# The decay matrix of a Mamba-2 block from one running sum per tile, spread by one-column selectors, in place of masked products made on GpSimd

## Chip, core and metric

The kernel runs on one core of a Trainium2 chip. The metric is the device time of one execution in microseconds (us): the median over several runs, beside the time of the one execution that was profiled.

## What is computed

The input `u` has 4 sequences of 1024 tokens by 512. One block is a Mamba-2 mixer (16 heads of 64 channels, a state of 128, chunked scan), a residual and a layer norm; then a gated feed-forward layer with ternary weights, a residual and a second layer norm. The part that the change touches is the chunked scan; the reference works in chunks of 64 tokens, and the kernel does the same sums in chunks of 128:

```
dA_cs = cumsum(dt * A)                      # within a chunk, per head
diff  = dA_cs[i] - dA_cs[j]
L     = exp(where(j <= i, diff, -inf))      # decay from token j to token i
M     = CB * L * dt
y_diag = einsum(M, x)
states = einsum(exp(dA_cs[last] - dA_cs) * dt, B, x)
y_off  = einsum(C, prev_state, exp(dA_cs))
```

For one chunk, L is one 128 x 128 matrix for each of the 16 heads: four PSUM banks of 128 x 512, four heads to a bank, with the source token j on the partitions and the target token i along the row.

## The kernel before

The 4096 tokens are 8 tiles (t = 0 to 7) of 512, each of four chunks (q = 4t to 4t + 3). `whole_plan()` writes one list of stages by hand, and each of the five engine programs walks that list in order and issues its own part of each stage. So the list is the order of every engine's queue, and a wait in an engine's program holds everything behind it on that engine. Semaphores carry the waits (`p_` for TensorE, `a_` for ScalarE, `v_` for VectorE, `g_` for GpSimd).

A tile goes through three stretches:

- **The mixer's projection** (`mixer_step`): per 128 channels a matmul group (`xbc`, L557), the convolution's taps on VectorE (L1068), tanh and silu, and a transpose (`turn`, L584). Within it the step sizes are made: `dt_chain` is a chain of small VectorE operations that ends in `a16`, and `decays` (L592, L790, L1090) makes three tables of exponentials with matmuls against triangles. From tile 1 on, these steps alternate with the feed-forward stages of the tile before (`up`, `hid`, `down`: L676, L845, L1180, L1186, L854, L1190, L685). In each feed-forward step VectorE's L1190 needs ScalarE's L854, which needs VectorE's L1186.
- **The chunks** (`phase2`): for each chunk the decay matrix (`L`), the state's output and its update (`ystate`, `nstate`), the product with x (`y`), the gate (L1144, L1148), the row's mean square (`rms`), the scaled row's transposes (`turny`, L648), and the output projection (`out`, L658). The last four `down` stages of the feed-forward layer of the tile before, each with a second norm (`stats`, `store`), are spread over the chunks. The chain from `y` to `turny` is VectorE L1144 and L1148 for each half, ScalarE L818, GpSimd L1315 and L1317, ScalarE L820, TensorE L648. While it runs, TensorE works on `cb`, `z` and one `down`.
- **The first steps of the next tile**, begun in the chunks: in the first chunk VectorE takes the largest absolute value of the next tile's input (L906), and GpSimd reduces it over the partitions (`umax`, L1211).

The decay matrix before the change: for each chunk GpSimd makes four masked products (stage `mask`, L1279, two halves of the heads with a high and a low 16-bit part each): row i of `am` holds a token's log decay where k <= i and zero elsewhere. TensorE multiplies each bank twice by a strict triangle (L614, two matmuls of 512 columns), which sums the log decays from j + 1 to i and leaves zero above the diagonal. ScalarE takes one exponential per bank (L808), and VectorE multiplies the bank by the masked CB (L1120). `mask` for chunk q + 1 stands in two places of the list: its first half behind `skip` of chunk q and its second half behind `cb` and `z` of q + 1. In the first chunk the first half stands ahead of the second norm's three small operations (`row_scale`, L1221, L1223, L1225) and of `umax`.

GpSimd's cross-partition reduction (L1211, L1260) and its ordinary operations need different code; the program has a load of code ahead of the reduction and another behind it.

Tile 0 is different: in its chunks the feed-forward weights are loaded, scaled and made ternary (`fabs` L741 on ScalarE, `fscale` L1260, `fquant` L1031 and L1033 on VectorE), and ahead of them W_out's scale is reduced over the partitions (`oscale`: L892, L1211). Eight PSUM banks are handed out in two rings of four.

Of the kernel before, what the change touches and what calls it, by code (L numbers as in the profile page):

```python
# [5 lines left out]
ALU = mybir.AluOpType  # L6
# [10 lines left out]
A_GAIN = 256.0  # L17
A_FLOOR = -60000.0
# [35 lines left out]
def build(nc, u, uT, W_inT, conv_w, conv_b, dt_bias, A_log, Dp, norm_w, W_outT, W_upT, W_gateT, W_downT, out):  # L54
# [24 lines left out]
    DT_OPS = 21  # L79
# [4 lines left out]
    with ExitStack() as ctx:  # L84
        def sb(name, shape, dt=F32):
            return ctx.enter_context(nc.sbuf_tensor(name, shape, dt))
# [7 lines left out]
        ones = sb("ones", [P, P])  # L94
        tri_le16 = sb("tri_le16", [P, P], F16)
        tri_gt16 = sb("tri_gt16", [P, P], F16)
# [26 lines left out]
        a16 = sb("a16", [P, 2, NC * H], F16)  # L123
# [3 lines left out]
        CBm = sb("CBm", [P, P])  # L127
# [4 lines left out]
        def cut(start, shape, dt=F32):  # L132
# [22 lines left out]
        am, at = cut(at, [4, DI], F16)  # L155
        xs, at = cut(at, [DI])
        yd, at = cut(at, [DI])
        assert at <= mixer_end
# [27 lines left out]
        p_cb, p_z, p_L, p_ys, p_ns = sem("p_cb"), sem("p_z"), sem("p_L"), sem("p_ys"), sem("p_ns")  # L186
# [3 lines left out]
        a_dte, a_dec, a_z, a_L = sem("a_dte"), sem("a_dec"), sem("a_z"), sem("a_L")  # L190
# [5 lines left out]
        v_halo, v_tap, v_silu, v_dt, v_dldt = sem("v_halo"), sem("v_tap"), sem("v_silu"), sem("v_dt"), sem("v_dldt")  # L196
# [8 lines left out]
        g_wsc, g_fresh, g_mask, g_xs, g_yd, g_sd, g_skip = (  # L205
            sem("g_wsc"), sem("g_fresh"), sem("g_mask"), sem("g_xs"), sem("g_yd"), sem("g_sd"), sem("g_skip"))
# [12 lines left out]
        def mixer_step(t, n):  # L219
# [13 lines left out]
            if n == 9:  # L233
                out.append(("decays", t))
# [41 lines left out]
        def phase2(t, ffn_t, ffn_rest, early, filler):  # L276
# [6 lines left out]
            for c in range(NC):  # L283
# [3 lines left out]
                if not last:  # L287
                    out.append(("mask", q + 1, 0))
# [43 lines left out]
        def whole_plan():  # L332
# [6 lines left out]
            plan += [("mask", 0, 0), ("mask", 0, 1), ("xs", 0)]  # L339
# [4 lines left out]
            for t in range(1, NT):  # L344
# [5 lines left out]
                plan += [("mask", NC * t, 0), ("mask", NC * t, 1), ("xs", NC * t)]  # L350
# [14 lines left out]
        def fills(stage):  # L365

            kind, i = stage[0], stage[1:]
            if kind in ("xbc", "turn", "decays", "cb", "z", "y"):
                return [((kind, *i), 0)]
# [16 lines left out]
        def emptied(key):  # L386
# [6 lines left out]
            if kind == "turn":  # L393
                return a_turn, turned(*i)
            if kind == "decays":
                return a_dec, i[0] + 1
# [146 lines left out]
        def tensor_program():  # L543
# [17 lines left out]
            for stage in plan:  # L561
# [15 lines left out]
                elif kind == "turn":  # L577
                    t, n = i
                    pe.wait_ge(g_const, 7)
# [5 lines left out]
                    ins.then_inc(p_turn, 1)  # L585
                elif kind == "decays":
                    t = i[0]
                    pe.wait_ge(g_const, 7)
                    pe.wait_ge(v_dt, DT_OPS * (t + 1))
                    b = bank("decays", t)  # L590
                    for k, w in enumerate((tri_le, tri_gt, ones)):
                        ins = te.matmul(b[:, k * NC * H:(k + 1) * NC * H], w[:, :], dts[:, 7, :], start=True, stop=True)  # L592
# [13 lines left out]
                elif kind == "L":  # L606
                    q = i[0]
                    for r in range(H // HQ):
                        g, lo = r * HQ // HG, (r * HQ % HG) * P
                        pe.wait_ge(g_const, 7)  # L610
# [80 lines left out]
        def scalar_program():  # L691
# [3 lines left out]
            for stage in plan:  # L695
# [46 lines left out]
                elif kind == "xbc":  # L742
# [3 lines left out]
                    if n == 0:  # L746
                        ac.wait_ge(p_L, 4 * NC * t)
# [34 lines left out]
                elif kind == "dt" and i[1] == 0:  # L782
                    ac.wait_ge(v_dt, DT_OPS * i[0] + 3)
                    act(dts[:, 2, :], dts[:, 1, :], ACT.Exp).then_inc(a_dte, 1)
                elif kind == "decays":
                    t = i[0]
                    ac.wait_ge(v_yoff, 2 * NC * t)
# [12 lines left out]
                elif kind == "L":  # L800
                    q = i[0]
                    for r in range(H // HQ):
                        if q == 0:
# [75 lines left out]
        def vector_program():  # L879
# [49 lines left out]
            def dt_chain(t, part):  # L929
# [29 lines left out]
                else:  # L959
# [9 lines left out]
                    step(ts(low, a, A_GAIN, A_FLOOR, ALU.mult, ALU.max))  # L969
                    dv.wait_ge(g_mask, 4 * NC * t)  # L970
                    step(ve.tensor_copy(a16[:, 0, :], low))
                    step(tt(a16[:, 1, :], low, a16[:, 0, :], ALU.subtract))
                    assert done[0] == DT_OPS * (t + 1)

            for stage in plan:
# [76 lines left out]
                elif kind == "conv":  # L1052
# [3 lines left out]
                    if n == 0:  # L1056
                        dv.wait_ge(p_L, 4 * NC * t)
# [27 lines left out]
                elif kind == "dt":  # L1085
                    dt_chain(*i)
                elif kind == "decays":
# [3 lines left out]
                elif kind == "cb":  # L1091
                    q = i[0]
                    dv.wait_ge(g_const, 7)
# [113 lines left out]
        def gpsimd_program():  # L1207
# [19 lines left out]
            for stage in plan:  # L1227
                kind, i = stage[0], stage[1:]
                if kind == "setup":
# [3 lines left out]
                    ge.affine_select(out=ident[:, :], in_=ones[:, :], compare_op=ALU.is_equal, fill=0.0, base=0,  # L1233
                                     pattern=[[-1, P]], channel_multiplier=1).then_inc(g_const, 1)
                    ge.affine_select(out=tri_le[:, :], in_=ones[:, :], compare_op=ALU.is_ge, fill=0.0, base=0,
                                     pattern=[[1, P]], channel_multiplier=-1).then_inc(g_const, 1)
                    ge.affine_select(out=tri_gt[:, :], in_=ones[:, :], compare_op=ALU.is_gt, fill=0.0, base=0,
                                     pattern=[[-1, P]], channel_multiplier=1).then_inc(g_const, 1)
                    gp.wait_ge(g_const, 5)
                    ge.tensor_copy(tri_le16[:, :], tri_le[:, :]).then_inc(g_const, 1)  # L1240
                    ge.tensor_copy(tri_gt16[:, :], tri_gt[:, :]).then_inc(g_const, 1)
# [126 lines left out]
```

## Time and profile before

| what | value |
|---|---|
| median of 3 runs | 1953.29 us (1952.44 to 1954.42) |
| the profiled execution, its own time | 1950.44 us |
| its span (first to last instruction) | 1949.2 us |
| TensorE matmuls busy | 1657.7 us (85%), 8272 |
| VectorE busy | 1263.3 us (65%), 2021 |
| ScalarE busy | 700.8 us (36%), 1119 |
| GpSimd busy | 650.5 us (33%), 585 |
| mean granted TensorE clock | 0.94 of full speed |

Busy time is the union of an engine's instructions. Idle time before a group is put down to the releaser that came last by the profile; "issue" is idle time that ends with no releaser in the profile. In a timeline each row has its start, its length, the engine, the line, what it writes and reads, how many were merged, and in brackets the idle time of the engine before it. A row's length for several merged matmuls runs from the first one's start to the last one's end.

### The profile page before, as it was taken

What the parts mean: (1) busy time and instruction counts of PE and PEld (TensorE: products, weight loads), DVE (VectorE), ACT (ScalarE), POOL (GpSimd) and SP (SyncE); (2) the same over time, 40 slices, a digit from 0 to 9 for tenths busy, and PEclk for the clock granted to TensorE, in tenths of its full rate; (3) what the DMA queues carried; (4) which work ended last, traced back from release to release, by engine and by line L of the source; (5) the groups of instructions that cost most, each with busy time, mean ns of one, the idle gap of its engine ahead of it and who ended that gap; (6) DMA issues with size and microseconds to landing.
All of it is one profiled execution on the core that took longest, in us unless ns stands there. A gap on an engine that the chain in (4) does not pass through costs nothing. (4 is left out here: it accounts for less than half of the span.)

```text
span 1949.2 us, 22169 instructions
## 1 busy us (share of the span) xinstructions
PE 1657.7 (85%) x8272; PEld 853.5 (44%) x8272; DVE 1263.3 (65%) x2021; ACT 700.8 (36%) x1119; POOL 650.5 (33%) x585
## 2 busy tenths in 40 slices
PE   3636679979999789979899788997899799999888
PEld 1323334445444344435444444444444354445443
DVE  4764777557767578557776577665775567766544
ACT  4724334323433335323443134323343224433222
POOL 2134610246104550236302561045502462036500
PEclk8768789989999899989999899998999899999999
DMA  5133330000100010000100000000100000000000
GB/s 185 63 123 133 136 118 1 0 17 17 33 1 6 17 38 6 1 6 23 38 1 1 17 18 32 1 6 17 38 7 1 11 17 17 1 1 17 17 1 22
DMA packets 26828, 58.67 MB, mean 30 GB/s; under 512 B 5728, under 2 KB 6240, under 8 KB 24672
## 3 DMA queue, kind: packets, MB, share of 16 engines
q1 hardware_dynamic: 26720, 57.24, 8.6%
q8 instruction: 66, 1.08, 0.2%
q14 instruction: 42, 0.34, 0.1%
HBM read 48.85 MB, written 8.39 MB: 29 GB/s over the span
## 5 line engine op out<-in xcount | busy, mean ns | idle before, releaser
L1279 POOL TENSOR_TENSOR work<-a,tri_le 128x1024 f16<-128x1024 f16 x128 | 256.2, 2024 | 503.1 <-PE ps L584 503.1
L676 PE MATMUL ps<-x1T,Wup 128*128 128x512 f16 x1024 | 244.4, 382 | 16.2 <-DVE work L1180 14.8
L557 PE MATMUL ps<-uTs,Win 128*128 128x512 f16 x960 | 226.0, 389 | 37.3 <-DVE Win L994 30.8
L676 PE MATMUL ps<-x1T,Wgate 128*128 128x512 f16 x1024 | 243.1, 380 | 0.0
L685 PE MATMUL ps<-Wdown,hid 128*128 128x512 fp8e4 x1024 | 229.7, 379 | 1.3 <-DVE hid L1190 0.8
L557 PE MATMUL ps<-Win,uTs 128*128 128x512 f16 (+1 forms) x1152 | 203.6, 326 | 5.4 <-DVE work L1144 4.9
L1190 DVE TENSOR_TENSOR hid<-work,hid 128x512 f16<-128x512 f32 x128 | 110.2, 861 | 134.3 <-ACT hid L854 134.3
L1101 DVE SCALAR_TENSOR_TENSOR work<-work,ps 128x512 f32<-128x512 f32 x64 | 43.9, 687 | 234.1 <-ACT work L798 234.1
L1068 DVE SCALAR_TENSOR_TENSOR work<-work,cw 128x512 f32<-128x512 f32 x240 | 179.8, 749 | 5.7
L658 PE MATMUL ps<-Wout,work 128*128 128x512 f16 x768 | 172.6, 382 | 5.6 <-DVE work L1156 5.6
L845 ACT ACTIVATE work<-ps,wsc 128x512 f32<-128x512 f32 x128 | 87.2, 686 | 212.0 <-PE ps L676 212.0
L557 PEld LDWEIGHTS ps<-uTs,Win 128*128 128x128 f16 x960 | 94.7, 100 | 153.7 <-issue 40.6
L676 PEld LDWEIGHTS ps<-x1T,Wup 128*128 128x128 fp8e4 x1024 | 100.1, 99 | 132.2 <-DVE work L1180 18.3
L648 PE MATMUL ps<-ident,work 128*128 128x128 f32 x256 | 43.2, 323 | 132.5 <-ACT work L820 132.3
L676 PEld LDWEIGHTS ps<-x1T,Wgate 128*128 128x128 fp8e4 x1024 | 100.6, 98 | 122.3 <-issue 2.7
L685 PEld LDWEIGHTS ps<-Wdown,hid 128*128 128x128 f16 x1024 | 99.5, 98 | 123.1 <-DVE hid L1190 5.7
L639 PE MATMUL ps<-work 128*128 128x64 f32 x1024 | 130.7, 285 | 16.0 <-DVE S L1137 8.1
L639 PEld LDWEIGHTS ps<-work 128*128 128x128 f32 x1024 | 128.7, 203 | 33.1 <-issue 19.1
L1221 POOL TENSOR_SCALAR st<-st 128x1 f32<-128x1 f32 x64 | 18.9, 295 | 367.7 <-DVE st L888 367.1
L557 PEld LDWEIGHTS ps<-Win,uTs 128*128 128x128 f16 x1152 | 90.4, 102 | 99.2 <-issue 21.6
L658 PEld LDWEIGHTS ps<-Wout,work 128*128 128x128 f16 x768 | 75.0, 98 | 97.2 <-issue 9.4
L854 ACT ACTIVATE hid<-work 128x512 f16<-128x512 f32 x128 | 80.1, 626 | 93.5 <-DVE work L1186 93.5
(154 smaller groups left out, 2403.2 us busy)
## 6 DMA issues: line engine op xcount, KB each, us to landing
uTf<-in_uT SPq DMA_DIRECT2D x8, 1024.0 KB, 5.5
hid<-in_W_upT SPq DMA_DIRECT2D x8, 1024.0 KB, 4.8
res<-in_u SPq DMA_DIRECT2D x32, 256.0 KB, 2.7
hid<-in_W_gateT SPq DMA_DIRECT2D x8, 1024.0 KB, 4.7
hid<-in_W_downT SPq DMA_DIRECT2D x8, 1024.0 KB, 5.5
out_y<-x SPq DMA_DIRECT2D x32, 256.0 KB, 2.0
hid<-in_W_inT SPq DMA_DIRECT2D x4, 512.0 KB, 8.4
work<-in_W_inT SPq DMA_DIRECT2D x1, 2048.0 KB, 13.0
```

The lines of the kernel that those rows point to most:

```text
L557: ins = te.matmul(dst, w if channels_out else x, x if channels_out else w, start=(k == 0 and wi == ui), stop=(k == KD - 1 and wi == 1))
L639: ins = te.matmul(b[:, (h - w * HW) * HD:(h - w * HW + 1) * HD], Lm[:, h, :], xdt[:, h * HD:(h + 1) * HD], start=True, stop=True)
L648: ins = te.transpose(b[:, x * P:(x + 1) * P], y[:, (XB * w + x) * P:(XB * w + x + 1) * P], ident[:, :])
L658: ins = te.matmul(b[:, :], yT[:, yi * XT + x, :], Wout[:, wi, x, :], start=(x == 0 and yi == wi), stop=(x == XT - 1 and yi == 1))
L676: ins = te.matmul(b[:, :], Wm[:, k, e * P:(e + 1) * P], x1T[:, part, k, :], start=(k == 0 and part == 0), stop=(k == KD - 1 and part == 1))
L685: ins = te.matmul(b[:, :], hid[:, part, n, c * P:(c + 1) * P], Wdown[:, half * EH + n, :], start=(n == 0 and part == 0), stop=(n == EH - 1 ...
L845: act(fth[:, n % 2, :], bank_of["up", t, e][:, :], ACT.Tanh, scale=UP_T).then_inc(a_ft, 1)
L854: act(hid[:, 0, e % EH, :], fh[:, n % 2, :], ACT.Copy).then_inc(a_hid, 1)
L1068: stt(acc[:, r, :], pre[:, s, 1 + tap:1 + tap + T], cw[:, ct, tap:tap + 1], acc[:, r, :], ALU.mult, ALU.add).then_inc(v_tap, 1)
L1101: stt(zw, zw, 1.0, bank_of["z", q, w][:, :], ALU.add, ALU.mult).then_inc(v_zs, 2)
L1190: tt(hid[:, 1, e % EH, :], fh[:, n % 2, :], hid[:, 0, e % EH, :], ALU.subtract).then_inc(v_hid, 1)
L1279: ge.tensor_tensor(am[:, 2 * g + part, :].rearrange("p (h i) -> p h i", h=HG), a16[:, part, c * H + g * HG:c * H + (g + 1) * HG].unsqueeze ...
```

## The change

The masked products and the stage `mask` go. A new stage `cs`, ahead of `decays`, makes one running sum per tile: TensorE multiplies the log decays, copied three times into `a_wide` with empty columns between (96 columns), by the triangle `tri_le`, which leaves the running sum of every head along a row, three times over, on 96 partitions of a bank. ScalarE copies it to 16 bits, VectorE makes two remainders, so `cs_row` holds each sum as three 16-bit parts. ScalarE also copies the negative sum with tokens on partitions (`neg_cs`) out of the bank of `decays`. For each bank of L, TensorE first puts -30000 above the diagonal (one matmul of 512 columns) and then adds, head by head, the head's running sum over all partitions: four matmuls of 128 columns whose weights are one column of `pick`, repeated 128 times. The other sum goes in as the exponential's bias, which is one number per partition and head, so ScalarE takes 16 exponentials of 128 columns per chunk in place of 4 of 512. `CBm` moves into the work area and so takes two more waits, and the first steps of the next tile wait for VectorE's product (`v_L`) in place of TensorE's banks (`p_L`).

```diff
@@ mixer_step
             if n == 9:
-                out.append(("decays", t))
+                out += [("cs", t), ("decays", t)]
@@ phase2 (and the two places ahead of it)
-                if not last:
-                    out.append(("mask", q + 1, 0))
...
-                    out += [("cb", q + 1), ("z", q + 1, 0), ("mask", q + 1, 1)]
+                    out += [("cb", q + 1), ("z", q + 1, 0)]
@@ tensor_program
+                elif kind == "cs":
+                    t = i[0]
+                    pe.wait_ge(g_const, G_CONST)
+                    pe.wait_ge(v_dt, DT_OPS * (t + 1))
+                    b = bank("cs", t)
+                    for c in range(NC):
+                        ins = te.matmul(b[0:CS, c * P:(c + 1) * P], a_wide[:, c, :, :].rearrange("p s h -> p (s h)"),
+                                        tri_le[:, :], start=True, stop=True)
+                    ins.then_inc(p_cs, 1)
...
                     for r in range(H // HQ):
-                        g, lo = r * HQ // HG, (r * HQ % HG) * P
-                        pe.wait_ge(g_const, 7)
-                        pe.wait_ge(g_mask, 4 * q + 2 * (g + 1))
                         b = bank("L", q, r)
-                        for part in range(2):
-                            ins = te.matmul(b[:, :], tri_gt16[:, :], am[:, 2 * g + part, lo:lo + T],
-                                            start=part == 0, stop=part == 1)
+                        te.matmul(b[:, :], ident16[:, :], future[:, :].unsqueeze(1).broadcast_to([P, HQ, P]),
+                                  start=True, stop=False)
+                        for k in range(HQ):
+                            ins = te.matmul(b[:, k * P:(k + 1) * P],
+                                            pick[:, r * HQ + k:r * HQ + k + 1].broadcast_to([CS, P]),
+                                            cs_row[:, c * P:(c + 1) * P], start=False, stop=k == HQ - 1)
                         ins.then_inc(p_L, 1)
@@ scalar_program
+                elif kind == "cs":
+                    t = i[0]
+                    ac.wait_ge(p_L, 4 * NC * t)
+                    ac.wait_ge(p_cs, t + 1)
+                    act(cs_row[:, :], bank_of["cs", t][0:CS, :], ACT.Copy).then_inc(a_cs, 1)
                 elif kind == "decays":
                     t = i[0]
+                    ac.wait_ge(a_L, 4 * NC * t)
+                    ac.wait_ge(p_dec, t + 1)
+                    act(neg_cs, bank_of["decays", t][:, 0:NC * H], ACT.Copy, scale=-1.0).then_inc(a_ncs, 1)
...
-                        act(Lm[:, r * HQ:(r + 1) * HQ, :],
-                            bank_of["L", q, r][:, :].rearrange("p (h i) -> p h i", h=HQ), ACT.Exp,
-                            scale=1.0 / A_GAIN).then_inc(a_L, 1)
+                        for h in range(r * HQ, (r + 1) * HQ):
+                            ins = act(Lm[:, h, :], bank_of["L", q, r][:, h % HQ * P:(h % HQ + 1) * P], ACT.Exp,
+                                      bias=neg_cs[:, q % NC * H + h:q % NC * H + h + 1])
+                        ins.then_inc(a_L, 1)
@@ dt_chain
-                    step(ts(low, a, A_GAIN, A_FLOOR, ALU.mult, ALU.max))
-                    dv.wait_ge(g_mask, 4 * NC * t)
-                    step(ve.tensor_copy(a16[:, 0, :], low))
-                    step(tt(a16[:, 1, :], low, a16[:, 0, :], ALU.subtract))
+                    step(ts(a, a, A_FLOOR, None, ALU.max))
+                    dv.wait_ge(p_cs, t)
+                    dv.wait_ge(g_const, G_CONST)
+                    step(ve.tensor_copy(a_wide[:, :, :, 0:H],
+                                        by_chunk(a).unsqueeze(2).broadcast_to([P, NC, 3, H])))
@@ vector_program
+                elif kind == "cs":
...
+                    dv.wait_ge(a_cs, t + 1)
+                    tt(b[mid, :], b[mid, :], cs_row[mid, :], ALU.subtract).then_inc(v_cs, 1)
+                    dv.wait_ge(v_cs, 3 * t + 1)
+                    ve.tensor_copy(cs_row[mid, :], b[mid, :]).then_inc(v_cs, 1)
+                    dv.wait_ge(v_cs, 3 * t + 2)
+                    tt(cs_row[low, :], b[low, :], cs_row[low, :], ALU.subtract).then_inc(v_cs, 1)
@@ gpsimd_program
-                elif kind == "mask":
...
-                    for part in range(2):
-                        ge.tensor_tensor(
-                            am[:, 2 * g + part, :].rearrange("p (h i) -> p h i", h=HG),
-                            a16[:, part, c * H + g * HG:c * H + (g + 1) * HG].unsqueeze(2).broadcast_to([P, HG, P]),
-                            tri_le16[:, :].unsqueeze(1).broadcast_to([P, HG, P]), ALU.mult).then_inc(g_mask, 1)
```

GpSimd's set-up also changes: two casts go, and two fills, a cast, a product and three small selects come (`a_wide`, `ident16`, `future`, `pick`).

Three places show how the queues move. GpSimd in the first chunk of tile 2, before (L1301 is the state's decay, L1309 the skip's sum, L1279 the masks, L1221 to L1225 the second norm's scale, the first ISA row a load of code, the second the reduction, L1315 and L1317 the mean square):

```order
L1301 TENSOR_TENSOR S<-S,dec 128x1024
L1309 TENSOR_TENSOR work<-work 128x512 x2
L1279 TENSOR_TENSOR work<-a,tri_le 128x1024 x2
L1221 TENSOR_SCALAR st<-st 128x1
L1223 TENSOR_TENSOR st<-st,minus_half 128x1
L1225 TENSOR_SCALAR st<-st 128x1
L1211 ISA
L1211 ISA sc<-sc 128x1
L1315 ISA
L1315 TENSOR_SCALAR st<-st 128x1
```

The same stretch now (L1337 is the state's decay, L1345 the skip's sum, L1261 to L1265 the second norm's scale, L1251 the reduction, L1351 the mean square):

```order
L1337 TENSOR_TENSOR S<-S,dec 128x1024
L1345 TENSOR_TENSOR work<-work 128x512 x2
L1261 TENSOR_SCALAR st<-st 128x1
L1263 TENSOR_TENSOR st<-st,minus_half 128x1
L1265 TENSOR_SCALAR st<-st 128x1
L1251 ISA
L1251 ISA sc<-sc 128x1
L1351 ISA
L1351 TENSOR_SCALAR st<-st 128x1
```

The two masks stood between the skip's sum and the second norm's scale; now nothing does.

VectorE where `cs` stands in the mixer's projection, now (L1111 is silu, L1128 the product that was L1090, L1220, L1226 and L1230 a feed-forward step):

```order
L1111 SCALAR_TENSOR_TENSOR work<-work 128x512
L1120 TENSOR_TENSOR ps<-ps,cs_row 64x512
L1122 CAST cs_row<-ps 64x512
L1124 TENSOR_TENSOR cs_row<-ps,cs_row 32x512
L1128 TENSOR_TENSOR dts<-dec,dts 128x64
L1220 SCALAR_TENSOR_TENSOR work<-work,ps 128x512
L1226 SCALAR_TENSOR_TENSOR work<-work,ps 128x512
L1230 TENSOR_TENSOR hid<-work,hid 128x512
```

Before, L1090 followed L1084 at once; now three operations stand between them, ahead of the feed-forward steps.

ScalarE in the second chunk's turn of a tile, now (L822 is the gate's tanh, L834 the exponentials, L857 and L863 the first norm of the chunk before):

```order
L822 ACTIVATE work<-ps,sc 128x512
L834 ACTIVATE work<-ps,dts 128x128 x16
L857 ACTIVATE x<-x,st 128x512
L863 ACTIVATE x1T<-ps 128x4x128
L844 ACTIVATE work,st<-work 128x1024
```

One row of four exponentials (L808, 128x512) has become one of sixteen.

## Rows read from the trace of the kernel before

**Rows 1.** Waits: engine, line <- awaited, total us, times, longest us.
```profile
PE ps L648 <- ACT work L820: 132.3, 29, 16.4
```

**Rows 2.** Timeline of tile 2, first chunk: start us, us, engine line op, [idle before].
```profile
624.90 3.75 POOL L1279 TENSOR_TENSOR work<-a,tri_le 128x1024 f16<-128x1024 f16 x2
...
625.63 2.25 DVE L906 TENSOR_REDUCE sc<-uTf 128x1 f32<-128x2048 f32 x1
...
628.74 0.60 POOL L1221 TENSOR_SCALAR st<-st 128x1 f32<-128x1 f32 x1
...
636.74 0.38 POOL L1211 PARTITION_ALL_REDUCE sc<-sc  x1 [5.96 <-issue]
...
643.79 0.18 POOL L1315 TENSOR_SCALAR st<-st 128x1 f32<-128x1 f32 x1 [6.68 <-issue]
...
645.89 1.97 PE L648 MATMUL ps<-ident,work 128*128 128x128 f32 x8 [12.78 <-ACT work L820]
```

**Rows 3.** Timeline, GpSimd's small operations in the second chunk.
```profile
660.13 0.22 POOL L1221 TENSOR_SCALAR st<-st 128x1 f32<-128x1 f32 x1 [6.23 <-DVE st L888]
...
661.11 0.27 POOL L1225 TENSOR_SCALAR st<-st 128x1 f32<-128x1 f32 x1
```

**Rows 4.** Timeline, VectorE's gate and TensorE's transposes, second to fourth chunk.
```profile
665.75 2.33 DVE L1148 SCALAR_TENSOR_TENSOR work<-work,sc 128x512 f32<-128x512 f32 x1
...
673.77 1.09 PE L648 MATMUL ps<-ident,work 128*128 128x128 f32 x8 [1.45 <-ACT work L820]
...
693.13 1.74 DVE L1148 SCALAR_TENSOR_TENSOR work<-work,sc 128x512 f32<-128x512 f32 x1
...
700.55 1.09 PE L648 MATMUL ps<-ident,work 128*128 128x128 f32 x8 [1.19 <-ACT work L820]
...
721.99 0.75 DVE L1148 SCALAR_TENSOR_TENSOR work<-work,sc 128x512 f32<-128x512 f32 x1
```

**Rows 5.** Timeline of tile 3's projection, where `decays` stands and the first `down`.
```profile
786.37 0.23 DVE L1090 TENSOR_TENSOR dts<-dec,dts 128x64 f32<-128x64 f32 x1 [1.70 <-ACT dec L790]
...
794.40 0.69 DVE L1190 TENSOR_TENSOR hid<-work,hid 128x512 f16<-128x512 f32 x1 [0.76 <-ACT hid L854]
...
795.15 1.84 PEld L685 LDWEIGHTS ps<-Wdown,hid 128*128 128x128 f16 x10 [0.57 <-DVE hid L1190]
```

**Rows 6.** Groups by line and shape: xcount | busy us, mean ns | idle us.
```profile
L808 ACT ACTIVATE work<-ps 128x512 f32<-128x512 f32 x128 | 65.6, 601 | 1.8 <-DVE hid L1190 1.8
L763 ACT ACTIVATE work<-ps,cb,sc 128x512 f32<-128x512 f32 x80 | 61.7, 772 | 0.0
...
L1144 DVE TENSOR_TENSOR work<-work,ps 128x512 f32<-128x512 f32 x64 | 43.5, 679 | 7.1 <-PE ps L639 6.8
...
L790 ACT ACTIVATE dec<-ps 128x192 f32<-128x192 f32 x8 | 2.7, 334 | 0.0
```

**Rows 7.** Timeline, one chunk's exponentials (ScalarE) and products (VectorE).
```profile
651.92 2.05 ACT L808 ACTIVATE work<-ps 128x512 f32<-128x512 f32 x4
...
654.91 2.48 DVE L1120 TENSOR_TENSOR work<-work,CBm 128x512 f32<-128x512 f32 x4
```

**Rows 8.** Timeline, TensorE: one chunk's L matmuls, and narrow matmuls.
```profile
677.29 1.89 PE L614 MATMUL ps<-work,tri_gt 128*128 128x512 f16 x8
...
750.26 1.35 PE L557 MATMUL ps<-Win,uTs 128*128 128x16 f16 x48
```

**Rows 9.** Timeline of tile 0: GpSimd's masks and reductions.
```profile
89.03 7.45 POOL L1279 TENSOR_TENSOR work<-a,tri_le 128x1024 f16<-128x1024 f16 x4 [14.90 <-PE ps L584]
...
105.94 0.38 POOL L1211 PARTITION_ALL_REDUCE wsc<-wsc  x1 [5.75 <-issue]
...
130.97 6.77 POOL L1279 TENSOR_TENSOR work<-a,tri_le 128x1024 f16<-128x1024 f16 x2
...
144.20 0.57 POOL L1211 PARTITION_ALL_REDUCE sc<-sc  x1 [6.46 <-issue]
...
194.81 0.40 POOL L1260 PARTITION_ALL_REDUCE wsc<-wsc  x1 [7.61 <-issue]
```

More of the change, by code:

```diff
@@ L16 @@
 W_TOP = 32768.0
-A_GAIN = 256.0
-A_FLOOR = -60000.0
+A_FLOOR = -120.0
+FUTURE = -30000.0
 NORM_GAIN = 1024.0
@@ L78, in build @@
     TURNED = CT - 1
-    DT_OPS = 21
+    DT_OPS = 20
+    CS = 6 * H
+    G_CONST = 12
     assert L == 2 * T and NS == P and DI == 2 * T and D == T and HD * 2 == P
@@ L93, in build @@
         tri_gt = sb("tri_gt", [P, P])
-        ones = sb("ones", [P, P])
-        tri_le16 = sb("tri_le16", [P, P], F16)
-        tri_gt16 = sb("tri_gt16", [P, P], F16)
+        ones = sb("ones", [P, 1])
+        ident16 = sb("ident16", [P, P], F16)
+        future = sb("future", [P, P], F16)
+        pick = sb("pick", [CS, H], F16)
+        cs_row = sb("cs_row", [CS, T], F16)
+        a_wide = sb("a_wide", [P, NC, 3, 2 * H])
         minus_half = sb("minus_half", [P, 1])
@@ L122, in build @@
         dts = sb("dts", [P, 10, NC * H])
-        a16 = sb("a16", [P, 2, NC * H], F16)
+        neg_cs = dts[:, 3, :]
         dec = sb("dec", [P, 3, NC * H])
@@ L126, in build @@
         st = sb("st", [P, 2, NC, 16])
-        CBm = sb("CBm", [P, P])
         WORK = 11272
@@ L185, in build @@
         p_xbc, p_dt, p_turn, p_dec = sem("p_xbc"), sem("p_dt"), sem("p_turn"), sem("p_dec")
-        p_cb, p_z, p_L, p_ys, p_ns = sem("p_cb"), sem("p_z"), sem("p_L"), sem("p_ys"), sem("p_ns")
+        p_cs, p_cb, p_z, p_L, p_ys, p_ns = sem("p_cs"), sem("p_cb"), sem("p_z"), sem("p_L"), sem("p_ys"), sem("p_ns")
         p_y, p_ty, p_out, p_tx = sem("p_y"), sem("p_ty"), sem("p_out"), sem("p_tx")
@@ L338, in whole_plan @@
             plan += merged(mix[XT + 1:], win[XT + 8:])
-            plan += [("mask", 0, 0), ("mask", 0, 1), ("xs", 0)]
+            plan.append(("xs", 0))
             plan += merged(wo, wf[:6])
@@ L349, in whole_plan @@
                 plan += mix[0] + merged(mix[1:], ffn[:-4])
-                plan += [("mask", NC * t, 0), ("mask", NC * t, 1), ("xs", NC * t)]
+                plan.append(("xs", NC * t))
                 plan += phase2(t, t - 1, ffn[-4:], t + 1 < NT, [])
@@ L367, in fills @@
             kind, i = stage[0], stage[1:]
-            if kind in ("xbc", "turn", "decays", "cb", "z", "y"):
+            if kind in ("xbc", "turn", "cs", "decays", "cb", "z", "y"):
                 return [((kind, *i), 0)]
@@ L394, in emptied @@
                 return a_turn, turned(*i)
+            if kind == "cs":
+                return v_cs, 3 * (i[0] + 1)
             if kind == "decays":
@@ L585, in tensor_program @@
                     ins.then_inc(p_turn, 1)
+                elif kind == "cs":
+                    t = i[0]
+                    pe.wait_ge(g_const, G_CONST)
+                    pe.wait_ge(v_dt, DT_OPS * (t + 1))
[4 more added lines that the diff above has]
+                    ins.then_inc(p_cs, 1)
                 elif kind == "decays":
                     t = i[0]
-                    pe.wait_ge(g_const, 7)
+                    pe.wait_ge(g_const, G_CONST)
                     pe.wait_ge(v_dt, DT_OPS * (t + 1))
                     b = bank("decays", t)
-                    for k, w in enumerate((tri_le, tri_gt, ones)):
-                        ins = te.matmul(b[:, k * NC * H:(k + 1) * NC * H], w[:, :], dts[:, 7, :], start=True, stop=True)
+                    for k, w in enumerate((tri_le[:, :], tri_gt[:, :], ones[:, :].broadcast_to([P, P]))):
+                        ins = te.matmul(b[:, k * NC * H:(k + 1) * NC * H], w, dts[:, 7, :], start=True, stop=True)
                     ins.then_inc(p_dec, 1)
@@ L746, in scalar_program @@
                     if n == 0:
-                        ac.wait_ge(p_L, 4 * NC * t)
+                        ac.wait_ge(v_L, 4 * NC * t)
                         ac.wait_ge(p_ns, 2 * NC * t)
@@ L1056, in vector_program @@
                     if n == 0:
-                        dv.wait_ge(p_L, 4 * NC * t)
+                        dv.wait_ge(v_L, 4 * NC * t)
                         dv.wait_ge(p_ns, 2 * NC * t)
```

49 lines of the change are left out of this document (29 added, 20 removed).

## The prediction, made before the change was run

> **What bounds the kernel now.** I read the page's table of engines first: TensorE is busy 85% of the span, GpSimd 33%. So 256 us of masks leaving GpSimd are worth nothing by themselves; only what TensorE waits for counts. The waits by line come next: one group is half of TensorE's idle time, the transposes of the gated row, L648, behind ScalarE's L820, 132.3 us in 29 waits, the longest 16.4 [rows 1]. The end of the chain that they wait for passes GpSimd (L1315, L1317), so I read the timeline of a tile's chunks with GpSimd beside TensorE.
>
> In the first chunk of tile 2 the reader sees what holds it. Two masks run from 624.90 to 628.65; behind them the second norm's L1221 starts at 628.74; the reduction L1211 starts at 636.74 after 5.96 us of idle "issue", which is the code load, so GpSimd was free of ordinary work at 630.78; a second load of 6.68 us stands before L1315; TensorE starts L648 at 645.89, having idled 12.78 us [rows 2]. VectorE's operand of the reduction (L906) was ready at 627.88 [rows 2]: the masks, not the operand, came last.
>
> In the second and third chunk GpSimd is in time, but masks run beside VectorE's gate: one L1148 takes 2.33 us in the second and 1.74 in the third, against 0.75 in the fourth, where no mask runs. TensorE's transposes there wait 1.45 and 1.19 us [rows 4].
>
> **The change, part by part.**
>
> *The masks leave the first chunk.* GpSimd's queue would reach L1221 at 624.90, where the masks began; its operand comes from the statistics that stand ahead of L906 on VectorE, so at about 625.7 [rows 2]. It starts then, in place of 628.74. Its three operations then cost 1.25 us, as from 660.13 to 661.38 where they run alone [rows 3], not the 2.04 of here. GpSimd is free at 627.0 in place of 630.78: 3.8 us gained. If the load begins only with the operand (627.88), it is 2.9. What comes after is unchanged: two loads, L1315, L820. The other 9 us of the wait stay. TensorE is idle there, so the 3.8 go to the path whole, in tiles 1 to 6 (the last tile has no next input to reduce).
>
> *The gate in the second and third chunk.* Without masks L1148 costs 0.75: 1.6 us less in the second, 1.0 in the third [rows 4]. The second wait ends whole (1.45; past it TensorE's own `down` is last), of the third 0.2 stay: 2.45 per tile.
>
> *Tile 0.* Four masks (7.45 us) stand ahead of W_out's reduction, which starts at 105.94 after a load of 5.75 and on which TensorE's long pause there rests; two slow ones (6.77) end at 137.74, ahead of the reduction at 144.20; two more (3.75, as in [rows 2]) stand ahead of the one at 194.81 [rows 9]. I take 6.8, 6.7 and 3.7 us; the first is kept below 7.45 since two products stay before it. With the gate's 2.6 that is 19.8.
>
> *The new stage `cs`.* TensorE's four small matmuls and the two ScalarE copies go beside other work: ScalarE is busy 36%. On VectorE it is otherwise. Its L1090 now waits 1.70 us for ScalarE's table, until 786.37 [rows 5]. In its place VectorE will wait for ScalarE's copy of the bank (0.60, the price of 512 columns from PSUM, L808) and then take three operations of 512 columns on 64, 64 and 32 partitions. The nearest row is L1144, 512 columns with one operand in PSUM, 0.679 [rows 6]: 2.0 us together, some 2.1 with their mutual waits, and some 0.4 more until the copy is there (an estimate: the copy's 0.60 lies mostly within today's 1.70 of waiting). Queued behind them are L1090 and the feed-forward step L1180 to L1190. That step's first end, L1190 at 794.40, is what TensorE's `down` (L685) waits for even now, 0.57 us [rows 5]; the chain to it on VectorE has no slack but one round trip to ScalarE (0.76). So the 2.5 us go to TensorE, in all eight tiles: 20 us. Bounds: nothing, if TensorE's next `up` absorbs the delay; 3.3, if each of the three also pays a wait like that 0.76.
>
> *L on TensorE.* Now eight matmuls of 512 columns take 1.89 us per chunk [rows 8], 0.236 each. Per bank one of them stays and four of 128 columns, with a weight load each, take the place of the other. No row has that pair in 16 bits. A quarter of 0.236 is 0.059; eight transposes of 128 columns in fp32 take 1.09 [rows 4], 0.136 each; 48 pairs of 16 columns in 16 bits take 1.35 [rows 8], 0.028 each, so a weight load alone does not set the pace. I take 0.075, nearer to the 16-bit rows, with bounds 0.059 and 0.136: per bank 4 x 0.075 - 0.236 = +0.064, per chunk +0.26, on the path in three of four chunks (in the first TensorE waits anyway): +0.8 per tile. The Trainium skill speaks against the change here ("TensorE: Matmul & The Clock Gate", back-to-back issue gap): streams of a weight load and a matmul go at about 81 ns per matmul of 128 columns. By that the 24 chunks would cost another 16 x 0.006 x 24 = 2 us and the time be 1924; no row of this case has the pair.
>
> *Exponentials.* Four of 512 columns become sixteen of 128 with a pointer bias. By rows: 601 ns for 512 and 334 for 192 columns give 0.834 ns a column; 128 columns then take 281; L763, with two pointers, takes 772, so a pointer is worth 85 [rows 6]: 366. Four L808 in a row take 2.05 us and not 2.40 [rows 7], an overlap of 118 each: a pitch of 0.248, 4.0 us per chunk where 2.05 were. What hides it: they start at 651.92, and VectorE begins its products L1120 only at 654.91, four of 0.62, so the last starts about 656.75 [rows 7]. Sixteen may thus take 4.83, 0.302 each. If the cover is gone, every nanosecond counts 512 times. Ends: 0.248 and 0.452 (772 less 384 columns, both pointers, no overlap).
>
> *Edits at nothing.* The set-up's extra microsecond on GpSimd lies beside the first loads; the decays' `neg_cs` copy (64 columns) on ScalarE beside projection matmuls; first steps waiting for `v_L` in place of `p_L`, 2 to 3 us later, have over 10 us before TensorE needs them.
>
> **Sum.** Tiles 1 to 6: -3.8 - 1.45 - 1.0 + 2.5 + 0.8 = -2.95 each, -17.7. Tile 0: -19.8 + 3.3 = -16.5. Tile 7, whose masks hold nothing: +3.3. Together -30.9, from 1950.4 to 1919.5 for a run like the profiled one. That one lay 2.85 below the median of the three; carried over, **1922 us**, range of this case alone 1908 to 1936. A measurement can tell about 0.2% (4 us) from no change.
>
> **Rivals.**
>
> *ScalarE comes late (slower).* Place: the sixteen exponentials, before VectorE's L1120 and then TensorE's y. For it: one pointer operand and sixteen starts, and no row of back-to-back pointer exponentials; against it: the overlap of L808. Above 0.302 each one costs the excess 512 times; from 0.362 the gain of 30.9 is used up. With the pointer and no overlap (0.366): 1955, no change, chance 0.09. At 0.452: 512 x 0.150 = 77 more, 1999, chance 0.07. Beside this the Trainium skill ("ScalarE: Activation LUTs", what ACT_TABLE_LOAD costs) has about 280 ns plus 0.833 a column with a pointer bias, less some 93 of overlap: 0.294 as an estimate, which would be just hidden.
>
> *Narrow matmuls go at the pitch of the fp32 ones (0.136).* 16 x 0.061 = 0.98 per chunk, 24 chunks: +23, 1945, chance 0.09. For it: a weight load per 128 columns; against: the 16-column pairs at 0.028.
>
> *The `cs` detour is absorbed.* TensorE's queue in the projection has other matmuls and only 0.57 of wait shows: -20, 1902, chance 0.11.
>
> *The relief does not reach TensorE: the change takes masks away, but the reductions start no sooner*, since the load or its operand came last after all. Then only the gates gain, 2.45 per tile against the 3.3 that `cs` and L cost (tile 0: 2.6): 6 x 0.85 + 0.7 + 3.3 = +9, 1962, slower, chance 0.10. Against it: the idle time ahead of each reduction begins where GpSimd's queue ends [rows 2, 9].
>
> **How the numbers follow.** Forecast 0.54; the five rival outcomes 0.09, 0.07, 0.09, 0.11, 0.10. Faster: forecast, narrow matmuls and absorbed detour, 0.74. Same: 0.09. Slower: 0.07 + 0.10 = 0.17. The range leaves out the two slower cases (0.17) and takes in 1902 and 1955 with a few us on each: 1897 to 1957.
>
> **What would show it.** In the timeline after: in the first chunk the second norm's scale right behind the skip's sum, the reduction some 3.8 us earlier against TensorE's last matmul, and the wait of the transposes 9 in place of 12.8; in chunks two and three L1148's successor at 0.75 and no wait above 0.3; in the projection three VectorE rows of about 0.68 and the wait of `down` grown from 0.57 to about 3; sixteen exponentials in about 4 us, and one chunk's L matmuls in about 2.1. I am wrong if the exponentials take over 4.8, if L takes over 2.7, if the three rows are there and `down` waits no longer, or if the reductions keep their places.

## The result and the profile after

The changed kernel takes 1905.69 us (median of 4 runs, 1902.5 to 1907.66), the one before 1952.87 beside it: a ratio of 0.9756, 95% interval 0.9741 to 0.977. It was forecast faster at 1922, in a range of 1897 to 1957. The direction is right and the gain larger: 47 us where 31 were forecast. The profiled execution took 1905.17 us, its span 1903.9 (before: 1950.44 and 1949.2), so the sum below is made on 45.2 us of span.

From the page's table of engines, of the kernel after (engine, busy us, share, instructions):

```profile
PE 1667.7 (88%) x8720; PEld 877.9 (46%) x8720; DVE 1231.8 (65%) x2037; ACT 775.4 (41%) x1519; POOL 387.4 (20%) x462
```

TensorE has 448 instructions more and is busy 10 us longer; GpSimd lost 263 us of work. What counts is the wait of the gated row's transposes, L664 now, which stood at 132.3 us in 29 waits [rows 1]. The waits after:

```profile
PE ps L664 <- ACT work L846: 85.0, 16, 9.7
```

47 us of wait are gone, and 13 of the 29 waits. The first chunk of tile 2 in the timeline after, GpSimd and TensorE beside [rows 2]:

```profile
604.59 0.22 POOL L1261 TENSOR_SCALAR st<-st 128x1 f32<-128x1 f32 x1 [0.55 <-DVE st L914]
...
605.56 0.27 POOL L1265 TENSOR_SCALAR st<-st 128x1 f32<-128x1 f32 x1
...
611.71 0.38 POOL L1251 PARTITION_ALL_REDUCE sc<-sc  x1 [5.88 <-issue]
619.12 0.18 POOL L1351 TENSOR_SCALAR st<-st 128x1 f32<-128x1 f32 x1 [7.03 <-issue]
...
621.21 1.97 PE L664 MATMUL ps<-ident,work 128*128 128x128 f32 x8 [9.25 <-ACT work L846]
```

GpSimd now waits for VectorE's statistics where its own masks held it; its three operations take 1.24 us, the code load follows, and TensorE waits 9.25 us where it waited 12.78. Both loads are still there: 5.88 and 7.03.

To see where all 45 us went I cut the span at three instructions of each tile: the start of its first L, of its first transposes and of its fourth transposes. (In tile 2 these are, before, 614.5, 645.9 and 729.8; after, 593.25, 621.21 and 702.6.) Summed over the tiles, in us of span:

| stretch | predicted | measured |
|---|---|---|
| tile 0 (its new stage and L included) | -16.5 | -18.3 |
| first chunk, tiles 1 to 6 | -22.8 | -21.3 |
| second to fourth chunk, tiles 1 to 6 | -9.9 | -15.8 |
| tile 7's chunks | +0.8 | -3.1 |
| projections of tiles 1 to 7 | +17.5 | +12.9 |
| after the last chunk | 0 | +0.3 |
| together | -30.9 | -45.2 |

### The profile page after: what moved, and what is told of

Its sections match the earlier page's. It is cut to its first block and busy times, and to the rows that moved or that the text cites. A ratio compares the mean times of both kernels' runs of the same rounds, so it can differ in the third digit from the quotient of the medians.

```text
span 1903.9 us, 23311 instructions
## 1 busy us (share of the span) xinstructions
PE 1667.7 (88%) x8720; PEld 877.9 (46%) x8720; DVE 1231.8 (65%) x2037; ACT 775.4 (41%) x1519; POOL 387.4 (20%) x462
## 5 line engine op out<-in xcount | busy, mean ns | idle before, releaser
L1230 DVE TENSOR_TENSOR hid<-work,hid 128x512 f16<-128x512 f32 x128 | 98.0, 766 | 139.2 <-ACT hid L880 139.2
L1326 POOL TENSOR_TENSOR work<-xtok,dts 128x1024 f32<-128x1024 f32 x32 | 61.3, 1917 | 532.0 <-ACT xtok L797 524.5
L834 ACT ACTIVATE work<-ps,dts 128x128 f32<-128x128 f32 x512 | 135.2, 418 | 2.1 <-DVE hid L1230 1.8
L664 PE MATMUL ps<-ident,work 128*128 128x128 f32 x256 | 43.0, 322 | 85.0 <-ACT work L846 85.0
```

The source lines that it names most:

```text
L834: ins = act(Lm[:, h, :], bank_of["L", q, r][:, h % HQ * P:(h % HQ + 1) * P], ACT.Exp, bias=neg_cs[:, q % NC * H + h:q % NC * H + h + 1])
L1230: tt(hid[:, 1, e % EH, :], fh[:, n % 2, :], hid[:, 0, e % EH, :], ALU.subtract).then_inc(v_hid, 1)
L1326: ge.tensor_tensor(heads(xs, H), heads(xtok[:, c, :], H), dts[:, 8, c * H:(c + 1) * H].unsqueeze(2).broadcast_to([P, H, HD]), ALU.mult).th ...
```

## The experiments

Differences are told in us by the ratio to the runs of before on the same chip, times 1952. The changed kernel's own ratio is 0.9756.

**e1 to e4: the masks back, unread.** Two constants are multiplied in the masks' shape, in their places in GpSimd's queue, into a scratch.

```diff
+                elif kind == "mask":
...
+                    for part in range(2):
...
+                        ge.tensor_tensor(am[:, masked[0] % 2, :].rearrange("p (h i) -> p h i", h=8),
+                            future[:, 0:8].unsqueeze(2).broadcast_to([P, 8, P]),
+                            ident16[:, :].unsqueeze(1).broadcast_to([P, 8, P]), ALU.mult).then_inc(g_mask, 1)
```

> The changed kernel with the sixteen masked products of tile 0 put back on GpSimd in their old places; they write a scratch that nothing reads. Theory (masks stand ahead of tile 0's reductions): 15 to 19 us slower than the changed kernel, 1921 to 1925, with the reductions at about their old distances from the end of GpSimd's queue. Rival (the change gained through the new L and the new exponentials, not through GpSimd's queue): within 3 us of 1906.

> The changed kernel with only the two masks back that stood ahead of the second norm's scale in the first chunk of tiles 1 to 6 (twelve products in all; nothing reads them). Theory (they push back the start of the reduction's code load): 6 x 3.75 = 22 us slower, 1924 to 1930, and the wait of the transposes in the first chunk back from 9.3 to about 12.8. Rival (the load or its operand was last anyway): under 4 us, 1906 to 1910.

> The changed kernel with all other masks of tiles 1 to 7 back (nothing reads them): none ahead of a reduction, most beside VectorE's gate. Theory (a mask slows a VectorE operation with two SBUF operands that runs beside it, and the gate is on the path): 2.5 us in each of tiles 1 to 6 and up to 2.7 in tile 7, so 12 to 19 us, 1918 to 1925, with L1148's successor at 1.7 to 2.3 us in the second and third chunk. Rival (VectorE has slack there): under 4 us.

> All masks back, unread: the changed kernel but for the relief of GpSimd. Theory (the whole gain is the relief, and the new stage costs some 14 us): the three costs add up to 50 to 60 us, 1956 to 1966, so slower than the kernel before. Rival (the three overlap, or the new L itself gains): 1930 to 1950.

Measured: e1 0.9878 (0.9864 to 0.9893), 24 us slower than the changed kernel; e2 0.9875 (0.9858 to 0.9891), 23 slower; e3 0.9871 (0.9856 to 0.9886), 22 slower; e4 1.0091 (1.0076 to 1.0106), 65 slower, and 0.9% slower than the kernel before. The three parts add up to 69, all together cost 65: nearly independent. Each rival that gave GpSimd's relief no weight is out; e1, e3 and e4 cost more than the theory said.

e2 in the timeline, first chunk of tile 2, the masks between the skip's sum and the second norm's scale:

```profile
606.98 3.75 POOL L1332 TENSOR_TENSOR work<-future,ident 128x1024 f16<-128x1024 f16 x2
610.81 0.60 POOL L1267 TENSOR_SCALAR st<-st 128x1 f32<-128x1 f32 x1
...
618.73 0.38 POOL L1257 PARTITION_ALL_REDUCE sc<-sc  x1 [5.88 <-issue]
...
628.87 1.97 PE L669 MATMUL ps<-ident,work 128*128 128x128 f32 x8 [13.62 <-ACT work L851]
```

The wait is back, 13.62 for 9.25. e3 in VectorE's timeline, the gate in the second chunk:

```profile
644.25 2.33 DVE L1193 SCALAR_TENSOR_TENSOR work<-work,sc 128x512 f32<-128x512 f32 x1
647.81 1.07 DVE L1193 SCALAR_TENSOR_TENSOR work<-work,sc 128x512 f32<-128x512 f32 x1
```

and the same two in the kernel after:

```profile
641.62 0.75 DVE L1188 SCALAR_TENSOR_TENSOR work<-work,sc 128x512 f32<-128x512 f32 x1
643.60 0.75 DVE L1188 SCALAR_TENSOR_TENSOR work<-work,sc 128x512 f32<-128x512 f32 x1
```

An unread mask slows the gate exactly as a read one did [rows 4]: it is the work beside it, not the data. In e3 the second to fourth chunk take 84.9 us per tile, after the change 81.4, before 84.1.

**e5, e6 and e10: the new stage.** e5 drops VectorE's three operations; e6 moves them two steps of the projection on (`if n == 11: out.append(("cs_parts", t))`); e10 makes the sum for tile 0 alone, so TensorE's matmuls for it and ScalarE's two copies go from the other tiles as well.

> The changed kernel without VectorE's three operations of the new stage (left out: the middle and low parts of the running sum, so the decays come from three copies of its high part). Theory as predicted (the detour on VectorE costs TensorE 2.5 us per tile): 17 us faster in seven tiles, about 1889. Theory after reading the trace (the detour shows in two waits, 0.49 and 0.81 us, against 0.08 before; the rest of the 2.2 us per tile is TensorE's own 0.87 for the sum): 1.0 to 1.4 us in seven tiles, 7 to 10 us faster, 1896 to 1899. Rival (absorbed): within 3 us.

> The changed kernel with VectorE's three operations moved two steps of the projection later, where VectorE waits for TensorE's down; the matmuls and ScalarE's copies stay. If the detour is a matter of place, this gives what leaving the three out gives (7 to 10 us by the trace, 17 by the prediction); if it is a matter of VectorE's total work, nothing.

> The changed kernel with the running sum made for tile 0 alone (left out: the sums of tiles 1 to 7, whose decays are then tile 0's). Theory (the stage costs VectorE's 7 us, as e5 showed, and seven times TensorE's own 0.87): 13 us faster than the changed kernel, 1889 to 1894. Rival (TensorE's matmuls for the sum lie beside other waits): no more than e5, about 1897.

Measured: e5 0.9723 (0.971 to 0.9737), 6.4 us faster than the changed kernel; e6 0.9721 (0.9705 to 0.9736), 6.8, both just under the 7 to 10 expected from the trace; e10 0.9694 (0.9675 to 0.9714), 12.1. So the price of VectorE's part is the place of the three operations, as leaving them out brings no more than moving them; with TensorE's matmuls and ScalarE's copies gone too (e10) it is 12.1. In the cut by tiles the projection takes 112.1 us after, 110.45 in the tiles of e5 and e6 that hold no dip of the clock (below), 109.83 in e10 and 110.03 before: 1.65 for VectorE, 0.62 for TensorE's matmuls and ScalarE's copies together, which no run separates. The rows in the kernel after (tile 3; TensorE, VectorE):

```profile
756.46 1.04 PE L596 MATMUL ps<-tri_le,a_wide 128*96 128x128 f32 x8
...
759.15 0.69 DVE L1120 TENSOR_TENSOR ps<-ps,cs_row 64x512 f32<-64x512 f32 x1 [1.95 <-ACT cs_row L805]
759.88 0.68 DVE L1122 CAST cs_row<-ps 64x512 f16<-64x512 f32 x1
760.60 0.68 DVE L1124 TENSOR_TENSOR cs_row<-ps,cs_row 32x512 f16<-32x512 f32 x1
...
762.06 1.90 PE L692 MATMUL ps<-x1T,Wup 128*128 128x512 f16 x8 [0.49 <-DVE work L1220]
...
769.96 7.51 PE L701 MATMUL ps<-Wdown,hid 128*128 128x512 fp8e4 x34 [0.81 <-DVE hid L1230]
```

The operations cost what was forecast (0.68 each), but TensorE feels them as two waits, 0.49 and 0.81, not as 2.5.

**e7: the exponentials.** Four of 512 columns without the bias take the place of sixteen.

> The changed kernel with four exponentials of 512 columns per chunk in place of sixteen of 128 (left out: the source token's running sum, the bias). Theory (sixteen at 0.264 us each are hidden behind VectorE's products): within 3 us of 1906. Rival (ScalarE is late, VectorE's L1160 waits for it, 2.4 us in the profile): 5 us faster or more.

Measured 0.9752 (0.9738 to 0.9765): no difference from 0.9756. The sixteen are hidden. Their row in the kernel after, with the products behind them:

```profile
594.69 4.23 ACT L834 ACTIVATE work<-ps,dts 128x128 f32<-128x128 f32 x16 [0.30 <-DVE hid L1230]
...
597.93 2.57 DVE L1160 TENSOR_TENSOR work<-work 128x512 f32<-128x512 f32 x2 [0.34 <-ACT work L834]
```

**e8, e9, e11 and e12: what the first chunk waits for.** e8 is e6 with the largest value and its reduction moved out of the first chunk; e9 the same move in the kernel before; e11 the kernel before with two masks behind the mean square; e12 is e8 with tile 1's reduction beside W_out's.

```diff
-                if early and c < 3:
+                if early and c < 3 and (c or t == 0):
                     out.append(("uscale", t + 1, c))
...
+                if t + 1 < NT:
+                    ffn[downs[UMAX_AT]].append(("uscale", t + 1, 0))
```

> The changed kernel with the largest absolute value of the next tile's input (VectorE's L932 and GpSimd's reduction, with both its code loads) moved from the first chunk to the projection of the tile before it, behind the second down, for tiles 2 to 7, and with the three operations of the new stage as in the kernel above. If the 9.3 us of waiting that stayed in the first chunk are the two loads alone, each of six tiles gains 8 to 9 us beyond the moved operations' 7 to 10: 50 to 65 us, 1841 to 1856. Rival (VectorE's 2.25 us moves onto the path in the projection, or another wait takes over in the first chunk): 20 to 40 us.

> The kernel before the change, with the largest absolute value of the next tile's input and its reduction moved into the projection as in the kernel e8, masks in their places. Theory (the masks of the first chunk cost only by pushing back the reduction's code loads): their 23 us are gone, and what is left between this kernel and e8 is tile 0 (23) and the gates (22) less the new stage's price with its late parts (17 - 7): about 1860, 1851 to 1868. Rival (those masks hold the mean square's operations on GpSimd too, loads or not): 1873 to 1885.

> The kernel before the change, with the first half of the second chunk's masks moved behind the mean square's operations on GpSimd, so that nothing stands ahead of the second norm's scale and the reduction in the first chunk; no mask goes. Theory (place in GpSimd's queue, not the masks' work, is what the first chunk pays): 3 us or more in each of tiles 1 to 6 and some 6 in tile 0, less about 1 per tile for an L that then waits for its masks: 15 to 24 us faster than before, 1927 to 1936. Rival (four masks in a row behind L1317 delay L as much as they gain): 1945 to 1953.

> The kernel e8 with tile 1's largest value also out of tile 0's first chunk: its reduction stands ahead of W_out's, behind the same load of code, so two loads go. Theory (tile 0's first chunk waits for the loads as the others did): 8 to 14 us faster than e8, 1811 to 1818. Rival (tile 0 is bound by the weights' arrival and their quantization on VectorE): within 3 us of e8.

(`UMAX_AT` is 1, the second `down`.) e8: 0.9356 (0.9343 to 0.9369), 1825.49 us, 78 us faster than the changed kernel where 50 to 65 were forecast, and 71 faster than e6; the first chunk's wait is gone and the loads run while GpSimd has nothing else to do. Most of what it gained beyond the wait is TensorE's clock (below). e11: 0.9914 (0.9897 to 0.9932), 17 us faster than before with every mask still made: order alone gives the first chunk its gain (28.0 us from L to the transposes on the mean of tiles 1 to 6, the changed kernel's 28.1, before 31.7), and 2.1 us per tile come back in the next chunks. One of the waits there is L's for its masks, small in itself; the rest of the 2.1 was not taken apart:

```profile
637.93 1.04 PE L616 MATMUL ps<-work,tri_gt 128*128 128x512 f16 x4 [0.25 <-POOL work L1281]
```

e9: 0.9614 (0.9593 to 0.9636), 1878.83 us, 75 us faster than before, so this one move gains more than the whole change. It is the rival's time, and my theory falls in part. With no load in the first chunk the masks still stand ahead of GpSimd's small operations:

```profile
611.91 4.20 POOL L1283 TENSOR_TENSOR work<-a,tri_le 128x1024 f16<-128x1024 f16 x2
616.21 0.56 POOL L1225 TENSOR_SCALAR st<-st 128x1 f32<-128x1 f32 x1
...
621.85 1.09 PE L652 MATMUL ps<-ident,work 128*128 128x128 f32 x8 [1.72 <-ACT work L824]
```

L1225 waits behind them, and in ScalarE's queue the row's square stands behind the norm that needs L1225's scale, so TensorE waits 1.72 us per tile where e8 has no wait. From L to the first transposes e9 takes 20.3 us and e8 18.55, a difference of 1.8 where e2 and the changed kernel differ by 3.7: the masks cost through the loads and, with these gone, half as much through ScalarE's queue. That is 10.7 us in six tiles, about half of what e9 has beyond my 1860. Most of the rest is not the masks': six of e9's projections take 111.7 us or more, as one alone does before (the others 110.0 to 110.3), each with a dip of TensorE's clock like those told of below, where e8 has one: some 8 us more. So the rival's time is in part luck. The clock in tile 3's projection of e9:

```profile
739.80:746.00 6.20, 6.20 (x22) 0.73 0.00 0
```

e12: 0.9324 (0.9304 to 0.9345), 1821.69 us, some 6 us below e8 with intervals that touch: less than the 8 to 14 expected, and whether it beats e8 by its times stays unclear. The cut by tiles shows 4 us of it: tile 0's first chunk takes 42.25 us, against 46.1 to 47.2 in the other kernels without tile 0's masks. Both beat the changed kernel by 4%.

## Why the prediction was right, and where its sizes were off

**The first chunk** held: 21.3 us measured in six tiles for 22.8, through the mechanism named (masks, then the norm's scale, then the load), shown by e2's return of 23 us and of the wait.

**Tile 0** came out near (18.3 for 16.5) by luck, not by its terms. W_out's reduction started at 103.81 and not at 105.94, a gain of 2.1 for the 6.8 taken: GpSimd stood idle 8.09 us ahead of it, not 5.75. The reduction of tile 1's input came 9.5 us earlier for the 13.5 of the first two terms:

```profile
103.81 0.38 POOL L1251 PARTITION_ALL_REDUCE wsc<-wsc  x1 [8.09 <-issue]
...
134.69 0.38 POOL L1251 PARTITION_ALL_REDUCE sc<-sc  x1 [5.80 <-DVE sc L932]
```

Behind the second one stands VectorE's L932 and not the load: with the masks gone the operand is last there (it ended at 134.55). The first term was mis-sized by 4.7 us. Three things that the sum did not have, or had smaller, made up for it: the load behind the second reduction took 7.25 us for 8.92, the third reduction came 5.4 us nearer to the mean square ahead of it where 3.7 were taken, and the new stage, charged at 2.5 in this tile too, delays the first L by 1.2 (a rough figure: e9, which leaves tile 0 as it was, starts its first L 1.6 us sooner than the kernel before).

**The gates.** "2.45 per tile" was the sum of two waits of the transposes. All chunks after the first gained 2.6 per tile net, and e3 puts the masks' share at 3.5. The prediction counted the gate's first half alone; the second half was slowed as well, 1.07 for 0.75 in the second and in the third chunk (the second's rows stand under e3 above). From the transposes of the second chunk to those of the third the kernel before, e3 and e4 all take 26.8 us and the changed kernel 25.2: 1.6 there are the masks', and the rest of the change costs nothing. From the first chunk's transposes to the second's the rest of the change costs 0.75 by e3 and 0.3 by e4. In tile 2 the clock behind the long wait holds 0.66 and 0.15 of it: the same twelve projections of TensorE take 3.65 us before, 4.31 in e3, 3.80 in e4 and 4.14 in the changed kernel.

Tile 7 shows the masks alone ("Tile 7, whose masks hold nothing" is the step that failed). They hold two things there: the gate's second half, 1.07 for 0.75, and in GpSimd's queue the mean square (L1315 before, L1351 after), which started right behind two masks and now waits for ScalarE alone:

```profile
1784.89 4.64 POOL L1279 TENSOR_TENSOR work<-a,tri_le 128x1024 f16<-128x1024 f16 x2
1789.62 0.19 POOL L1315 TENSOR_SCALAR st<-st 128x1 f32<-128x1 f32 x1
```

```profile
1744.93 0.19 POOL L1351 TENSOR_SCALAR st<-st 128x1 f32<-128x1 f32 x1 [3.86 <-ACT work L844]
```

TensorE feels the delay at the matmuls of y, which waited 0.83 for VectorE's state update (L639 for L1137) in the last two chunks, and after the change

```profile
1764.01 2.00 PE L655 MATMUL ps<-work 128*128 128x64 f32 x16 [0.28 <-DVE S L1177]
```

The update itself takes 1.28 us with and without masks; it only comes later. In e3 tile 7's later chunks take 74.85 us against 73.22 after, and 74.81 before: 1.6 us there are the masks'. The other 1.5 of tile 7 came in its first chunk, which takes 21.2 or about 22.7 in different runs with and without masks, at a granted clock of 0.84 in the short ones (after, e4) and 0.77 or 0.78 in the long ones (before, e5, e6); they are not the change's.

**L on TensorE** was charged 0.8 us per tile and costs 0.13 in the three chunks on the path (from its first matmul to the next stage's 1.73 us per chunk before, 1.77 after, in tile 2). One bank in the kernel after:

```profile
593.25 0.38 PE L626 MATMUL ps<-future,ident 128*128 128x512 f16 x1
...
593.47 0.39 PE L629 MATMUL ps<-cs_row,pick 96*128 96x128 f16 x4
...
593.69 0.38 PE L626 MATMUL ps<-future,ident 128*128 128x512 f16 x1
```

Bank after bank comes every 0.44 us: 0.22 for the one matmul, 0.22 for the four, 0.055 each, just under the lower bound of 0.059 and not the 0.075 taken. The rival at 0.136 is out. The Trainium skill ("TensorE: Matmul & The Clock Gate", back-to-back issue gap) has about 81 ns for such a pair; here, with weights that are one column repeated, the measurement is 55, and it decides.

**The new stage** was charged 2.5 per tile on VectorE and nothing on TensorE and ScalarE; e5, e6 and e10 give 1.65 and 0.62. The total of the projections is near (12.9 for 17.5) for a partly wrong reason: "the 2.5 us go to TensorE" failed, as a third of the delay was absorbed, and that the "four small matmuls and the two ScalarE copies go beside other work" failed too. The argument that the chain had no slack rested on 0.57 us of waiting [rows 5], but that row is of a weight load (PEld), which overlaps the matmuls. The matmuls of `down` themselves hardly waited for L1190 before (total us, times, longest), and after:

```profile
PE ps L685 <- DVE hid L1190: 0.8, 3, 0.4
```

```profile
PE ps L701 <- DVE hid L1230: 6.6, 9, 1.2
```

So the sign asked for, a wait of about 3, did not come: it is 0.8 in most tiles. One projection (tile 4's) grew by only 0.4 in place of 2.1, because before the change it held a dip of the clock such as is told of below. The rival "absorbed" is out by e5 and e6.

**The exponentials** at a pitch of 0.264 us (4.23 for sixteen; 0.248 forecast) lie under the 0.302 at which cover ends, and e7 shows them worth nothing. By the Trainium skill ("ScalarE: Activation LUTs", what ACT_TABLE_LOAD costs) the estimate was 0.294; the trace is nearer to the one from rows.

In sum: of the 14.3 us by which the gain was larger, the later chunks of tiles 1 to 6 hold 5.9, the projections 4.6, tile 7 3.9 and tile 0 1.8, less 1.5 in the first chunks and 0.3 after the last chunk.

## What to carry to other kernels

Work on an idle engine is not free if it stands in that engine's queue ahead of a small step on the path: e11 took a third of the gain by order alone, and moving the reduction gained more than the whole change, in the kernel before (e9) as in the one after (e8). When a helper engine is relieved, cost what it frees three times: its own queue, the other engine it slowed beside it, and the loads that start sooner. A row-sized detour on a busy vector engine should be placed where that engine waits anyway (e6).

## What the runs showed of the hardware

A wait of nine microseconds costs more than itself. TensorE's granted clock in the first chunk of tile 2 after the change (the columns as the first line has them):

```profile
core 0: us, PE busy (x), PEclk, DMA share, GB/s
...
612.00:621.20 9.20, 0.00 (x0) 0.69 0.00 0
621.20:627.00 5.80, 5.79 (x21) 0.61 0.01 3
627.00:633.00 6.00, 6.00 (x41) 1.00 0.11 44
```

and in e8, where the wait is gone:

```profile
595.00:600.00 5.00, 5.00 (x29) 1.00 0.02 3
```

After the wait the same transposes take 1.97 for 1.04 and twelve projections 4.14 for 2.75: 2.3 us together. The rows, after and in e8:

```profile
622.98 4.14 PE L561 MATMUL ps<-Win,uTs 128*128 128x512 f16 x12
```

```profile
597.21 1.04 PE L670 MATMUL ps<-ident,work 128*128 128x128 f32 x8
598.09 2.75 PE L567 MATMUL ps<-Win,uTs 128*128 128x512 f16 x12
```

In the cut by tiles e8 is 9.6 us shorter up to the transposes and 2.3 shorter from there to the fourth, 11.9 per tile on the mean of tiles 1 to 6 where the wait alone was 9.4. The clock's records in these traces have two levels alone, 1.0 and 0.5 (2.4 and 1.2 GHz); 0.69 and 0.61 are means of stretches that hold both.

A shorter wait did it in some executions alone. A wait of 2.1 us for VectorE's L1220 (by the lines of the kernel after) at the start of the feed-forward part stands in the projections of all these profiles (2.29 before and in e9); in e5 four of tiles 2 to 7 show what tile 3 does here, right behind it, and take 1.7 us longer:

```profile
733.80:740.00 6.20, 6.14 (x21) 0.72 0.01 3
```

while tile 6 of the same run stays at full clock behind the same wait:

```profile
1398.00:1404.00 6.00, 5.95 (x28) 1.00 0.01 3
```

What decides between them stayed open; it blurs comparisons of 1 or 2 us per tile by as much. The profiled execution of e5 gained 3.8 us of span, and its four dips are 6.7 of what that lacks of 7 x 1.65; e6's gained 7.4, with one dip (1.7), a tile 7 longer by 1.6 and an end longer by 1.0.

Ahead of W_out's reduction in tile 0 GpSimd stood idle 5.6 to 5.9 us in each of the five kernels with tile 0's masks and 7.8 to 8.2 in each of the nine without, so with GpSimd free 4.5 us sooner the reduction came only 2 sooner. Two readings are left, and no run tried either. The DMA engines were busy for 0.71 of these 8.09 us, against 0.30 of the 5.75 before, and may have slowed the code load; or the load waited for the reduction's operand, which VectorE's L918 finished at 98.23, 5.6 us ahead of it. Against the second speaks the reduction at 134.69, which started 0.14 us after its operand, with its load done by then.
